# A loop over pairs of images, written out: sparse 3x3 convolution of 16 images on one core

### What does this kernel compute?

```python
def nm_sparsify_last(t, m=4, n=2):
    b = t.reshape(-1, m)
    a = jnp.abs(b)
    topv, _ = jax.lax.top_k(a, n)
    keep = (a >= topv[:, n - 1:n]) & (a != 0.0)
    return jnp.where(keep, b, 0.0).reshape(t.shape)

def reference(x, weight, bias_p):           # x: 16 x 128 x 112 x 112
    g = x.reshape(B, 32, 4, H, W)
    gn = (g - mean(g, (2, 3, 4))) / sqrt(var(g, (2, 3, 4)) + 1e-5)
    xs = sparsify over the channels of gn
    ws = sparsify over the input channels of weight
    return x + conv3x3(xs, ws, padding 1) + bias_p[None, :, None, None]
```

### What does the change do?

The loop over pairs of images becomes a loop of the program that writes the kernel: all 8 pairs are written out on each of the five engines that have slots. The instructions of a slot and their order stay; the loop's register, its branch, and the waits and addresses that are computed from it become constants.

```diff
--- before.py
+++ after.py
@@ -229,11 +229,9 @@
                 for s in range(CHUNKS):
                     slot(i, b, p, s, CHUNKS * b + s)
 
-            with eng.Fori(0, IMAGES // 2 - 1) as i:
+            for i in range(IMAGES // 2):
                 image(i, 0)
                 image(i, 1)
-            image(IMAGES // 2 - 1, 0)
-            image(IMAGES // 2 - 1, 1)
 
         def exists(c):
 
```

### Where does the old version spend its time?

One profiled execution on the slowest core, in us unless ns is written; L12 is line 12 of the kernel. 1 busy time (PEld: TensorE's weight loads), 2 busy tenths in 40 slices (PEclk: granted clock), 3 DMA queues, 4 the chain that ended last, 5 costly groups with the idle time before them and its releaser, 6 DMA issues.

```text
span 1941.3 us, 28329 instructions
## 1 busy us (share of the span) xinstructions
PE 1846.4 (95%) x9759; PEld 957.8 (49%) x9759; DVE 1799.8 (93%) x1998; ACT 1391.7 (72%) x1684; POOL 136.7 (7%) x247
## 2 busy tenths in 40 slices
PE   0499999999999999999999999999999999999998
PEld 0255554555545555455545555455554555555554
DVE  7999998999999999899999999999999999999982
ACT  4777787777777777777777777777777777775542
POOL 4000000000000000000000000000000000000000
PEclk9999999999999999999999999999999999999999
DMA  8556666566666666666675666656666666665421
GB/s 268 165 162 201 198 198 202 176 204 183 205 187 195 199 197 202 181 199 199 195 204 179 205 201 187 206 172 202 196 199 200 180 206 192 199 180 143 143 77 76
DMA packets 173032, 362.37 MB, mean 187 GB/s; under 512 B 72160, under 2 KB 144096, under 8 KB 172896
## 3 DMA queue, kind: packets, MB, share of 16 engines
q1 hardware_dynamic: 140640, 154.97, 33.3%
q0 software_dynamic: 32256, 205.54, 28.9%
HBM read 232.00 MB, written 128.45 MB: 186 GB/s over the span
## 4 chain that ended last, share of the span: by engine, by line
PE 85%; DVE 5%; ACT 4%; issue 3%; DMA 1%; POOL 1%; SPq 0%; DVEq 0%; ACTq 0%; POOLq 0%
PE banks L808 82%; PE banks L864 2%; ACT x L405 1%; DMA xs<-x 1%; ACT xb L397 1%; ACT junk L460 1%; DVE v L657 1%; DVE v L658 1%; DVE v L659 1%; SPq L271 0%; POOL v L340 0%; DVE first_part L535 0%; DVE m L664 0%; DVE v L656 0%; DVE parts L551 0%
## 5 line engine op out<-in xcount | busy, mean ns | idle before, releaser
L808 PE MATMUL banks<-x,w_hi 128*128 128x444 f16 (+3 forms) x4032 | 834.2, 352 | 0.0
L808 PE MATMUL banks<-v,w_sum 128*128 128x444 f16 (+1 forms) x2688 | 585.5, 354 | 31.3 <-issue 29.3
L808 PEld LDWEIGHTS banks<-x,w_hi 128*128 128x128 f16 x4032 | 395.3, 98 | 367.3 <-issue 2.0
L460 ACT ACTIVATE junk<-xs,shift 128x1792 f16<-128x1792 f32 x214 | 380.7, 1779 | 47.1 <-DVE shift L537 39.9
L808 PEld LDWEIGHTS banks<-v,w_sum 128*128 128x128 f16 x2688 | 263.6, 99 | 276.7 <-issue 36.5
L434 ACT ACTIVATE xs<-banks,w_pow 128x448 f32<-128x448 f32 x224 | 140.1, 625 | 280.5 <-PE banks L864 280.5
L808 PE MATMUL banks<-v,w_hi 128*128 128x444 f16 (+1 forms) x1344 | 329.2, 354 | 0.0
L808 PE MATMUL banks<-v,w_lo 128*128 128x444 f16 (+1 forms) x1344 | 328.8, 354 | 0.0
L647 DVE SCALAR_TENSOR_TENSOR x<-z,params,x 128x1792 f16<-128x1792 f32 x112 | 233.1, 2082 | 31.4 <-ACT x L405 31.3
L414 ACT ACTIVATE m<-banks 128x448 f16<-128x448 f32 x224 | 121.9, 544 | 157.8 <-PE banks L808 157.7
L641 DVE SCALAR_TENSOR_TENSOR z<-xs,params,mask_c 128x1792 f32<-128x1792 f32 x112 | 232.9, 2079 | 0.1
(11 more groups left out here) (85 smaller groups left out, 1249.8 us busy)
## 6 DMA issues: line engine op xcount, KB each, us to landing
xs<-x POOLq DMA_DIRECT2D x112, 896.0 KB, 4.9
out<-xs POOLq DMA_DIRECT2D x112, 896.0 KB, 3.8
xb<-x SPq DMA_DIRECT2D x444, 224.0 KB, 4.4
mask_dram<-mask_b SPq DMA_DIRECT2D x112, 224.0 KB, 2.8
mask_c<-mask_dram SPq DMA_DIRECT2D x112, 224.0 KB, 4.7
xs<-x SPq DMA_DIRECT2D x4, 224.0 KB, 7.7
v<-weight SPq DMA_DIRECT2D x1, 576.0 KB, 3.6
avg_c<-avg_chan SPq DMA_DIRECT2D x1, 64.0 KB, 11.8
```

What stands on the lines that cost most here:

```text
L460: nc.scalar.activation(junk[:, :], xs[:, p, pix(k)], ACT.Square if square else ACT.Identity, bias=shift[:, 0:1], scale=1.0, accum_out=sums ...
L808: return nc.tensor.matmul(dst[:, :, u:v], w, src[:, :, u + dx:v + dx], start=start, stop=stop, skip_group_check=True)
```

### How fast was the old version?

| What | Before |
|---|---|
| median of 3 runs | 1942.72 us (1940.36 to 1942.91) |
| the profiled execution, its own time | 1942.89 us |
| span of the profile | 1941.3 us |
| TensorE matmul busy | 1846.4 us (95%) |
| VectorE busy | 1799.8 us (93%) |
| ScalarE busy | 1391.7 us (72%) |
| granted TensorE clock, mean | 0.997 |
| instruction queue q8 | 91 packets, 1.49 MB |
| instruction queue q14 | 45 packets, 0.37 MB |
| PE instructions, matmul and weight load | 9759 each |
| DVE, ACT and POOL instructions | 1998, 1684, 247 |

### What did the forecast say?

TensorE was taken to bound the kernel where the loop runs. From 1942.7 us the forecast took off 11.4 us of issue waits at six branches back and 1.7 us of lowered clock, giving 1929.6 us, range 1925 to 1934.

### Faster or slower?

Run time went down by 0.99%.

The changed kernel takes 1924.06 us (median of 4 runs, 1920.29 to 1924.58) where the kernel before takes 1942.82 us (median of 4 runs, 1940.36 to 1943.99). That is 18.8 us, or 1.0%, less. The ratio on record is 0.9901, with a 95% interval of 0.9884 to 0.9918, that is, 16 to 23 us.

What follows compares the result with a forecast made beforehand.

Steps and rivals of the forecast that it cites:

- 11.4 us of "issue" in six places: TensorE's waits from 300 us on, none over 2.0 us, read as the loop's 6 branches back; the change removes 11.4 us.
- 1.7 us of lowered clock at the first: At 317.86 us, the next 42 matmuls took 9.67 us, neighbours 7.96, as the pause lowered the clock; 1.7 us, seen once.
- Constants instead of registers may shorten waits on the other engines, which buys nothing here.: Waits on engines other than TensorE may get shorter without registers; counted as no gain in the sum.
- 2.4 us of waits for VectorE's carried term: TensorE's other kind of wait from 300 us on, 2.4 us; named but not subtracted in the sum.
- The other side: Straight code outruns its fetching on TensorE, stopping about 2 us once an image: 18 us more, 1961 us; slower had chance 0.02.
- The last pair of images: Already written out; from 1700 us on its chain is TensorE's matmuls with 0.3% issue, speaking against straight code outrunning its fetching.
- could follow a TensorE that rests less: VectorE, 93% busy but idle 6 of 160 us before the first seam, can follow TensorE resting 2 us less in 230.

### Why was the prediction right in kind and short in size?

The forecast was 1929.6 us (1925 to 1934), faster; measured were 1924.06 us. The direction and the main cause held; the sum had 13.1 us in it, and 18.8 us came.

A "seam" here is the place where TensorE's loop returns to its head, six times in the kernel before. A half chunk is 43 matmuls of TensorE, of which the last adds a carried term that VectorE prepares; it usually takes 8.0 to 8.15 us.

**The main cause of the gain is that TensorE, which sets the end, no longer stops at six branches back to the loop's head.** With TensorE's program alone written out the kernel took 1926.02 us where the kernel before took 1941.91 us (ratio 0.9927), which is 14 to 16 us of the 18.8, and all six stops were gone. With a body of twice the length and 2 returns in place of 6 it took 1932.04 us and kept two stops of 2 us. The prediction read the 11.4 us of "issue" in six places as exactly this, and it was right: the stop is the fetch of the code at the branch's target. TensorE's instruction queue brought 91 packets of 16 KB with the loop and 76 without it; at each seam an extra packet starts 0.7 to 0.8 us before the last matmul ends; and six short branches back, put into the changed kernel where the seams had been, cost nothing (1922.18 us). The Trainium skill says so on its page "Runtime: NRT & Kernel Launch", section "Instruction fetch mechanics": "A taken branch whose target isn't in the current 2-page window forces a DMA fetch of the target page before execution can continue", and that the code is refilled in blocks of 16 KiB; the packets and the short branch agree. In this kernel a return cost 1.5 to 1.9 us of waiting in the mean of six.

**The six seams were sized about right.** They took 14.07 us in the profiles, and the prediction had 13.1: 11.4 us of named waiting and 1.7 us of lowered clock at the first. Each restart loses another 0.1 to 0.2 us, which it left out (10.06 us from one carried term to the next, where 8.01 is usual and 1.9 was called issue). The lowered clock, 3.4 us at the lower level, followed one of 20 such stops in four kernels, and stops of 2.05 and 2.08 us in the kernel with 2 returns had none, so the pause alone doesn't bring it. Without it the six seams cost 12.4 us.

**The step that failed is "Constants instead of registers may shorten waits on the other engines, which buys nothing here."** The prediction had TensorE's 2.4 us of waits for VectorE's carried term before it and left them out of the sum. They were twelve ends of a chain in which TensorE does wait for VectorE, once an image, where the statistics of the next image are put together; and 0.16 us of that chain was VectorE computing from the loop's register the values it was to wait for. Written out, the last instruction on the statistics and the next one on the combined rows start 0.20 us apart, not 0.36, and TensorE's carried term comes 0.17 us earlier: 1.94 us in the profiles over 14 half chunks. With VectorE alone written out the kernel took 1938.97 us where the one before took 1941.19 (ratio 0.9989, 0.998 to 0.9998), and the same half chunks were shorter by the same 0.17 us. With the loop kept but its body doubled, the waits stayed, so it is the registers and not the return. TensorE's own work once an image, in the half chunk behind with the products of the statistics, also went from 8.60 to 8.52 us, 14 times; this went with TensorE alone written out as well, and is nearly all of the 1.20 us found in the other half chunks. Together these are 3.1 us that the sum had at nothing, of the 5.7 us that it fell short; with them it would have come to 1926.5 us. The kernel before could have told: in its last pair of images, already written out, the half chunk with that wait took 8.14 us and the one behind it 8.51 us, where the loop's took 8.51 and 8.60.

**TensorE's stops were shorter where other engines were written out**, which the prediction had not thought of: with those four written out and TensorE looping they were 9.2 us in all, with VectorE alone 10.5 us, and before 11.4 us, in one execution each. The fetch itself was no faster: from the start of the packet to the next matmul it took 2.5 to 2.8 us in all of them. It started earlier, 1.0 to 1.5 us before the last matmul ended with four engines written out, against 0.7 to 0.8 us before. So the other engines' code isn't seen to slow the fetch. Why TensorE comes to its branch earlier then stays open. It costs the changed kernel nothing, since its stops are gone altogether.

**What is left is the start.** The profiled executions differ by 5.1 us up to the end of the second half chunk. The first carried term started at 93.3 us before and at 91.0 after. Over seven kernels, with one execution each, it came at 91.0, 91.6 and 92.6 us in the three with TensorE written out, and at 93.3 to 95.0 us in the four with TensorE's loop. Most of the difference is there at the first matmul of the convolution, at 70.5 us after and 72.6 us before, and that one stands ahead of TensorE's loop, in code that the change doesn't touch. So whether the change moves it or chance does is not shown. Behind it TensorE's clock was at its lower level, 1.2 GHz, for 6.8 us in the kernel before, where TensorE had just waited 4.9 us for VectorE; in the kernel after it had waited 3.0 us and went on at 2.4 GHz (it had 3.4 us at the lower level some 12 us earlier). The granted clock of the stretch around both, the kernel before and then the kernel after (core 0: us, busy times of PE, PEld, DVE, ACT, POOL, granted clock, DMA share, GB/s):

```profile
70.00:110.00 40.00, 30.48 (x131) 14.19 (x132) 38.12 (x50) 24.51 (x27) 1.06 (x2) 0.91 0.44 121
```

```profile
70.00:110.00 40.00, 34.16 (x158) 16.41 (x159) 39.41 (x52) 24.44 (x30) 1.61 (x3) 0.96 0.48 137
```

The kernel with TensorE alone written out, whose first carried term started at 92.6 us, took 9.56 us for the next half chunk, and not 8.16 or 10.94. How much of the start the medians hold can't be told: the parts found again in other traces, 12.4 us of seams, 1.9 and 1.2, leave 3.3 of the 18.8 us to it, the clock and the end, and the interval of the gain is 16 to 23 us. So a good part of the miss stays open.

**The other side** had been straight code that outruns its fetching, at 1961 us. It didn't come: 76 packets at an even pace, and no issue wait behind the preamble. The last pair of images of the kernel before, already written out, had shown it. That VectorE, idle for only some 5 us in the 160 before the first seam, could follow a TensorE that rests less was right too: from 300 us on TensorE is held up by it for about 0.19 us once an image, less than before.

### What carries over to other kernels?

Where the bounding engine has a long loop body (here two images, 9 to 10 packets of 16 KB by the 76 packets of all 16 images), look for waits called "issue" of 1.5 to 2 us, as many as the loop has returns: writing the loop out, or doubling its body, takes them away in proportion, and a branch over a few instructions need not be avoided. From what length of body on the price is paid was not measured. When a register goes, look also at the short dependent instructions of the engines that the bounding one waits for, however small that wait is: 0.17 us once an image was a tenth of the gain. Don't take a missing row of waits for no wait: compare starts. And write out the bounding engine first; it gave three quarters or more here.

### What did the runs show of the hardware?

- One return of TensorE over a body of two images costs it 1.9 us in the mean while the others loop too (1.97 at most), and 1.5 us while they don't (1.63 at most); over an empty body it costs nothing that shows in a half chunk of 8.00 to 8.01 us. From the start of the packet with the code to the next matmul it was 2.5 to 2.8 us in all of 20 returns. The Trainium skill has about 51 ns for a branch and about 108 ns for one with a comparison ("Advanced Engine Details and Errata", section "Control Flow Timing"); no run here resolves them.
- Six returns over the body of two images brought 15 packets of 16 KB more than straight code, and two returns over a body of four images brought 7 more. One was enough to go on: in the kernel before TensorE ran again 1.8 to 2.0 us after the last matmul, and the second packet started 4.2 to 4.9 us after it.
- A stop of 1.97 us was once followed by 3.4 us at TensorE's lower clock; the 19 other stops, of 1.3 to 2.1 us in four kernels, were not.
- Waits for values computed from a register put 0.16 us between two short VectorE instructions that depend on each other.
- A matmul is recorded as 0.35 us long while the next starts 0.19 us after it, so a wait of TensorE of 0.19 us, once an image, was in no row of waits.
